# Register loads of table values in a graph network kernel: four numbers a load in place of 32

## The chip, the cores and the metric

The kernel runs on one core of one Trainium2 chip. The metric is the device time of one execution in microseconds (us), as the median of several runs. The engines are TensorE (PE; PEld is its weight load), VectorE (DVE), ScalarE (ACT), GpSimd (POOL) and SyncE (SP). A small q behind an engine's name (PEldq, ACTq, SPq) means its sequencer, which fetches the engine's instructions in order, waits for semaphores, and loads and computes registers.

## The reference

There are 3125 nodes with 256 features each and 50000 edges, sorted by destination. Three graph convolutions and one layer that keeps the 32 largest neighbour features use the same adjacency matrix:

```python
deg = segment_sum(ones, dst) + 1.0
dinv = rsqrt(deg)
def conv(x, W, b):
    xw = x @ W
    agg = segment_sum(xw[src] * (dinv[src] * dinv[dst])[:, None], dst)
    return agg + (dinv * dinv)[:, None] * xw + b
h = relu(conv(x, W1, b1))
h = relu(conv(h, W2, b2))
x = layernorm(x + conv(h, W3, b3))
h_sparse = maxk(x @ W_neigh, 32)
neigh = segment_sum(h_sparse[src], dst) / maximum(deg_in, 1)[:, None]
out = layernorm(x + x @ W_self + neigh)
```

## The kernel before, in words

The kernel first builds the dense adjacency matrix `AT` (how many edges go from source to destination, float16) in SBUF, and then does each of the four aggregations as dense matmuls against it (L1086 and L1096). The change lies in the first part alone, the count, which takes the first quarter of the time.

**The count.** Destinations are cut into `NW` = 158 windows of 20 nodes. Edges are cut into `NG` = 391 groups of 128. A step is one pair of a group and a window that the group touches; since the edges are sorted there are at most `NSTEP` = 548 steps. For each step DVE makes a one-hot of the key (L748, 128x500) and, for eight steps at once, one of the source's place in its tile (L745, 128x1000), and PE multiplies the two into a PSUM bank (L1057). A window is one bank; there are 8 banks, and a window reuses the bank of the window 8 before it.

**Which bank** a step adds to depends on the data, so it is read from a table, as are two more things. Each of three queues reads its own table with `values_load_multi_w_load_instructions`, which here becomes one TENSOR_LOAD of up to `LOADS` numbers into registers of that engine's sequencer:

- PE (L1049) reads `bank_at`, one number for each of the 548 steps, and uses it in the address of the matmul's output at L1057.
- ACT (L580) reads `ends_at`, one number for each of the 79 pairs of windows: after how many steps the pair is complete. ACT waits for that count (L585), copies the two banks to `AT` (L586), zeroes them (L591) and goes on to the next pair. Behind four of the pairs it issues three DMAs (L597).
- SP (L393) reads `gate_at`, one number for each of the 138 gates. A gate stands ahead of each four steps (`GATE` = 4): SP waits until as many banks are free as the number says (L398) and lets PE go on (L399).

**What holds the queues together.** DVE may be at most 8 steps ahead of PE (`RING` = 8, L743). PE waits at every step for DVE's one-hot, at every eighth for L745's, and at every fourth for SP's gate. ACT waits for PE's count, and SP for ACT's zeroing. The steps are spread unevenly: the number of destinations falls as the square root, so the first pair of windows has some 46 steps, and late pairs some four.

```python
            for j0 in range(0, NGATE, LOADS):
                n = min(LOADS, NGATE - j0)
                _, free = nc.values_load_multi_w_load_instructions(
                    gate_at[0:1, j0:j0 + n], engines=[mybir.EngineType.SP], min_val=1, max_val=NW,
```

The same form stands at L578 to L582 for ACT (every `LOADS` pairs) and at L1047 to L1051 for PE (every `LOADS` steps). After the count come the aggregations, which no part of the change touches.

Of the kernel before, what the change touches and what calls it, by code (L numbers as in the profile page):

```python
# [52 lines left out]
LOS = 8  # L53
LORING = 2
GATE = 4
LOADS = 32
NOWHERE = 32000
ROUND = 1.5 * 2 ** 23
BANK = 512
# [58 lines left out]
def gnn(nc, x, src, dst, w1, b1, w2, b2, w3, b3, wself, wneigh, out):  # L118
# [236 lines left out]
    with nc.Block() as block:  # L355

        @block.sync
        def _(sp):
# [31 lines left out]
            gate = sp.alloc_register("gate")  # L390
# [3 lines that stand above are left out]
# [172 lines left out]
        def _(act):  # L566
# [10 lines left out]
            for j in range(PAIRS_W):  # L577
                if j % LOADS == 0:  # L578
                    n = min(LOADS, PAIRS_W - j)
                    _, ends = nc.values_load_multi_w_load_instructions(  # L580
                        ends_at[0:1, j:j + n], engines=[mybir.EngineType.Activation], min_val=1,
                        max_val=NSTEP, skip_runtime_bounds_check_because="counts of steps, at least one")  # L582
                b = 2 * j % BANKS
                act.reg_alu(count, act.to_reg(ends[j % LOADS]), 1, ALU.max)
                act.wait_ge(s_cnt, count)  # L585
# [428 lines left out]
        def _(pe):  # L1014
# [31 lines left out]
            for s in range(NSTEP):  # L1046
                if s % LOADS == 0:  # L1047
                    n = min(LOADS, NSTEP - s)
# [237 lines left out]
```

## Time and profile before

| | |
|---|---|
| median of 3 runs | 898.95 us (898.33 to 900.18) |
| the profiled execution's own time | 896.05 us |
| its span from first to last instruction | 894.2 us |
| busy: PE, DVE, ACT | 806.3, 456.6, 215.5 us |
| mean granted TensorE clock | 0.966 |
| count: first and last matmul of L1057 | 26.36 us and some 236.8 us |

Times in rows are microseconds from the start of the span. In a row of the timeline the first number is the start, the second the time that the group of instructions takes, and the brackets hold the engine's idle time ahead of it and what ended that. The page's slices are 22.4 us wide each.

### The profile page before, as it was taken

To read this page: it belongs to the slowest core of one execution; us is meant where nothing else is said; L and a number is where in the kernel's file an instruction comes from. 1 tells how busy PE (TensorE), PEld (TensorE's weight loads), DVE (VectorE), ACT (ScalarE), POOL (GpSimd) and SP (SyncE) were. 2 spreads that over 40 slices of the span, in tenths; PEclk is the share of its full clock that TensorE was granted. 3 is DMA by queue.
4 is the path that set the end of the run, shared out by engine and by line. 5 is a ranking of instruction groups with operands and counts; after the bars stand their busy time and mean duration, and the time that the engine had idled before them with its cause. 6 is when DMAs were issued, how large, how long until landed. Compare 5 with 4: busy or idle time off the path is not lost.

```text
span 894.2 us, 15674 instructions
## 1 busy us (share of the span) xinstructions
PE 806.3 (90%) x5180; PEld 560.5 (63%) x5180; DVE 456.6 (51%) x1445; ACT 215.5 (24%) x315; POOL 65.4 (7%) x103
## 2 busy tenths in 40 slices
PE   3777778676599999999999999999999999999996
PEld 1344444332346455555645555998899989999996
DVE  7899999887663212121411122147668767333222
ACT  1036787988830011010100000001111111100000
POOL 2000000000200000000000000021332221111000
PEclk9999898987799999999999999999999999999999
DMA  7100000000100000023000003302122143123110
GB/s 173 43 1 0 1 1 5 7 6 2 29 0 24 6 24 24 23 63 81 25 6 24 23 23 86 88 7 70 36 70 65 33 112 103 41 53 96 45 45 23
DMA packets 38030, 35.45 MB, mean 40 GB/s; under 512 B 3856, under 2 KB 37900, under 8 KB 37975
## 3 DMA queue, kind: packets, MB, share of 16 engines
q1 hardware_dynamic: 37615, 34.25, 14.8%
q10 hardware_dynamic: 360, 0.47, 0.4%
q8 instruction: 34, 0.56, 0.3%
q14 instruction: 21, 0.17, 0.1%
HBM read 19.77 MB, written 14.46 MB: 38 GB/s over the span
## 4 chain that ended last, share of the span: by engine, by line
PE 69%; DVE 15%; issue 6%; ACT 6%; DMA 1%; ACTq 1%; POOL 1%; SPq 1%; DVEq 0%; POOLq 0%
PE P L1086 30%; PE P L1096 25%; DVE SX L748 8%; ACT AT L586 5%; PE P L1057 4%; PE P L1158 4%; PE P L1208 3%; DVE lohot L745 2%; PE P L1141 2%; ACT P L591 1%; ACTq L597 1%; PE P L1196 1%; DVE SX L920 1%; DVE SX L991 1%; DVE B L985 1%
## 5 line engine op out<-in xcount | busy, mean ns | idle before, releaser
L1096 PE MATMUL P<-SX,AT 125*125 125x256 f16 x2500 | 278.7, 273 | 1.1 <-DVE SX L920 1.1
L1096 PEld LDWEIGHTS P<-SX,AT 125*125 (+1 forms) x2500 | 274.0, 137 | 2.7 <-issue 1.4
L1086 PE MATMUL P<-AT,SX 125*128 (+2 forms) x1400 | 271.3, 353 | 0.0
L1086 PEld LDWEIGHTS P<-AT,SX 125*128 125x128 f16 x1400 | 128.1, 97 | 136.1 <-issue 1.9
L1057 PE MATMUL P<-SX,lohot 128*128 128x500 f16 x548 | 158.3, 440 | 54.4 <-DVE SX L748 26.8
L1057 PEld LDWEIGHTS P<-SX,lohot 128*128 128x128 f16 x548 | 80.0, 148 | 132.3 <-issue 109.3
L748 DVE TENSOR_SCALAR SX<-SX 128x500 f16<-128x500 f16 x548 | 151.8, 345 | 3.0 <-PE P L1057 0.8
L586 ACT ACTIVATE AT<-P 128x1000 f16<-128x1000 f32 x79 | 78.1, 993 | 63.0 <-PE P L1057 62.9
L852 DVE SCALAR_TENSOR_TENSOR SX<-P,tabs,SX 125x256 f16<-125x256 f32 (+1 forms) x50 | 20.9, 477 | 129.4 <-ACT SX L623 129.4
L623 ACT ACTIVATE SX<-P,tabs 125x256 f16<-125x256 f32 (+1 forms) x50 | 19.8, 474 | 242.1 <-PE P L1158 242.1
L591 ACT ACTIVATE P<-zero 128x1000 f32<-128x1000 f32 x75 | 75.5, 1007 | 6.9
L920 DVE SCALAR_TENSOR_TENSOR SX<-P,tabs,SX 125x256 f32<-125x256 f32 x50 | 21.8, 476 | 84.6 <-PE P L1096 76.4
L745 DVE TENSOR_TENSOR lohot<-SX 128x1000 f16<-128x1000 f16 x69 | 46.6, 676 | 20.7 <-PE P L1057 20.3
L862 DVE TENSOR_SCALAR SX<-P 128x1000 f16<-128x1000 f32 (+1 forms) x14 | 15.2, 1088 | 68.8 <-PE P L1086 42.1
L985 DVE MAX8 B<-SX 125x8 f32<-125x256 f32 x100 | 37.4, 414 | 9.6 <-ACT SX L649 9.3
L541 POOL TENSOR_TENSOR SX<-SX,B 125x1024 f32<-125x1024 f32 (+1 forms) x7 | 14.8, 2113 | 354.5 <-DMA SX<-in_x 354.5
L991 DVE MATCH_REPLACE8 SX<-B,SX 125x256 f32<-125x256 f32 x100 | 40.2, 408 | 0.0
L1208 PE MATMUL P<-W,DG 128*125 128x512 f16 x150 | 34.6, 379 | 1.0 <-DVE DG L961 1.0
L871 DVE TENSOR_TENSOR SX<-P,SX 128x1000 f16<-128x1000 f32 (+1 forms) x7 | 7.6, 1087 | 50.6 <-ACT SX L614 50.6
L664 ACT ACTIVATE SX<-SX 125x256 f16<-125x256 f32 (+1 forms) x25 | 9.6, 417 | 83.9 <-DVE SX L995 83.8
L914 DVE TENSOR_SCALAR SX<-SX,mv,rstd 125x256 f32<-125x256 f32 x50 | 18.7, 414 | 18.6 <-POOL rstd L535 18.6
L1208 PEld LDWEIGHTS P<-W,DG 128*125 128x125 f16 x150 | 20.0, 136 | 11.1 <-DVE DG L961 1.2
(116 smaller groups left out, 362.7 us busy)
## 6 DMA issues: line engine op xcount, KB each, us to landing
SX<-xparts SPq DMA_DIRECT2D x15, 448.0 KB
SX<-in_x SPq DMA_DIRECT2D x12, 448.0 KB
xparts<-SX SPq DMA_DIRECT2D x10, 448.0 KB
base<-SX SPq DMA_DIRECT2D x25, 112.0 KB
SX<-base SPq DMA_DIRECT2D x6, 448.0 KB
out<-SX SPq DMA_DIRECT2D x12, 224.0 KB
xparts<-SX SPq DMA_DIRECT2D x23, 112.0 KB
SX<-xparts SPq DMA_DIRECT2D x15, 52.0 KB
```

What stands on the lines that cost most here:

```text
L586: act.activation(ATt[:, :, 2 * WIN * j:2 * WIN * (j + 1)].rearrange("p t (b c) -> p b t c", b=2), P[:, b:b + 2, 0:KEYS].rearrange("p b (t ...
L591: act.activation(P[:, b:b + 2, 0:KEYS], zero32[:, :].unsqueeze(2).broadcast_to([128, 2, KEYS]), ACT.Copy).then_inc(s_free, 2)
L745: dve.tensor_tensor(lohot[:, s // LOS % LORING, 0:TR, :], iota_lo, steplo[:, s:s + LOS].unsqueeze(1).broadcast_to([128, TR, LOS]), ALU.is_ ...
L748: dve.tensor_scalar(keyhot[:, s % RING, :], iota_key, stepkey[:, s:s + 1], None, ALU.is_equal).then_inc(s_hots, 1)
L920: last = dve.scalar_tensor_tensor(ring_tile(k, j), P[0:TR, bank + j // 2, (j % 2) * D:(j % 2 + 1) * D], scale[:, bass.ds(t0 + j, 1)], ring ...
L985: dve.max(top8[0:TR, v, r, :], row).then_inc(s_topk, 1)
L991: dve.match_replace(neigh_left[v], top8[0:TR, v, r, :], row, GONE).then_inc(s_topk, 1)
L1057: pe.matmul(Pf[:, bass.ds(bank[s % LOADS], KEYS)], lohot[:, s // LOS % LORING, :, s % LOS], keyhot[:, s % RING, :], start=False, stop=True ...
L1086: last = pe.matmul(P[:, 2 * (k % 2) + h, 0:nt * TR], lhs, rhs, start=first and u == 0 and a == 0, stop=final and u == n - 1 and a == 1)
L1096: last = pe.matmul(P[0:TR, bank + j // 2, (j % 2) * D:(j % 2 + 1) * D], lhs, rhs, start=first and u == 0 and a == 0 and j % 2 == 0, stop=f ...
L1158: last = pe.matmul(P[0:TR, 6 + j // 2, (j % 2) * D:(j % 2 + 1) * D], hT[:, a, kt, j * TR:(j + 1) * TR], w, start=kt == 0 and (a, b) == PRO ...
L1208: last = pe.matmul(P[0:TR, 6 + slot2(k, j), :], x1T[:, slot2(k, j), a, h, :], W4p[h][b], start=h == 0 and (a, b) == PRODUCTS[0], stop=h == ...
```

## The change

One constant is changed, which sets how many numbers one register load brings in on each of the three queues:

```diff
 LORING = 2
 GATE = 4
-LOADS = 32
+LOADS = 4
 NOWHERE = 32000
```

The numbers read are the same, and so are the instructions of DVE and POOL. PE has 137 loads in place of 18 (17 of 32 numbers and one of 4), ACT 20 in place of 3 (32, 32 and 15 numbers), and SP 35 in place of 5 (four of 32 numbers and one of 10).

PE at the start of the count, with the first three loads of `bank_at`. Before (MATMUL is L1057, ISA computes its output address from the register):

```order
L1049 TENSOR_LOAD bank_at
L1057 ISA [waits step_lo_one_hots_ready,step_one_hots_ready,steps_may_go]
L1057 MATMUL P<-SX,lohot 128x500
L1057 ISA [waits step_one_hots_ready]
L1057 MATMUL P<-SX,lohot 128x500
L1057 ISA [waits step_one_hots_ready]
L1057 MATMUL P<-SX,lohot 128x500
L1057 ISA [waits step_one_hots_ready]
L1057 MATMUL P<-SX,lohot 128x500
L1057 ISA [waits step_one_hots_ready,steps_may_go]
L1057 MATMUL P<-SX,lohot 128x500
```

And now:

```order
L1049 TENSOR_LOAD bank_at
L1057 ISA [waits step_lo_one_hots_ready,step_one_hots_ready,steps_may_go]
L1057 MATMUL P<-SX,lohot 128x500
L1057 ISA [waits step_one_hots_ready]
L1057 MATMUL P<-SX,lohot 128x500
L1057 ISA [waits step_one_hots_ready]
L1057 MATMUL P<-SX,lohot 128x500
L1057 ISA [waits step_one_hots_ready]
L1057 MATMUL P<-SX,lohot 128x500
L1049 TENSOR_LOAD bank_at
L1057 ISA [waits step_one_hots_ready,steps_may_go]
L1057 MATMUL P<-SX,lohot 128x500
```

A load stands ahead of each wait for a gate, every four steps, where it stood ahead of every eighth gate.

ACT at the fourth and fifth pair of windows (DG holds the table `ends_at`). Before:

```order
L584 REGISTER_ALU
L586 ACTIVATE AT<-P 128x2x25x20 [waits step_counted]
L591 ACTIVATE P<-zero 128x2x500 [waits window_pair_evacuated]
L584 REGISTER_ALU
L586 ACTIVATE AT<-P 128x2x25x20 [waits step_counted]
```

And now:

```order
L584 REGISTER_ALU
L586 ACTIVATE AT<-P 128x2x25x20 [waits step_counted]
L591 ACTIVATE P<-zero 128x2x500 [waits window_pair_evacuated]
L580 TENSOR_LOAD DG
L584 REGISTER_ALU
L586 ACTIVATE AT<-P 128x2x25x20 [waits step_counted]
```

After every fourth pair a load stands between the zeroing and the next pair's copy; before, that was so after the 32nd and the 64th pair.

## Rows read from the trace of the kernel before

**Rows 1.** The page's slices, 40 over the span: DVE, ACT and clock

```profile
DVE  7899999887663212121411122147668767333222
ACT  1036787988830011010100000001111111100000
PEclk9999898987799999999999999999999999999999
```

**Rows 2.** The chain that ended last, 20 to 32 us (start, us, what)

```profile
23.73 2.06 SPq L393
26.36 3.98 PE P L1057 x9
```

**Rows 3.** Register loads by line and stretch: count, duration ns min/median/max, starts

```profile
L1049 PEldq TENSOR_LOAD <-bank_at x1: 2324/2324/2324, 23.8 to 23.8; - x1
L1049 PEldq TENSOR_LOAD <-bank_at x16: 2127/2132/2146, 36.0 to 218.1; - x16
L1049 PEldq TENSOR_LOAD <-bank_at x1: 335/335/335, 234.1 to 234.1; - x1
L580 ACTq TENSOR_LOAD <-DG x1: 1977/1977/1977, 139.2 to 139.2; - x1
L580 ACTq TENSOR_LOAD <-DG x1: 1635/1635/1635, 209.6 to 209.6; - x1
L393 SPq TENSOR_LOAD <-DG x1: 1877/1877/1877, 57.9 to 57.9; - x1
L393 SPq TENSOR_LOAD <-DG x1: 961/961/961, 217.6 to 217.6; - x1
```

**Rows 4.** DVE's timeline: the first instruction of a group of eight steps

```profile
38.85 0.68 DVE L745 TENSOR_TENSOR lohot<-SX 128x1000 f16<-128x1000 f16 x1 [0.36 <-PE P L1057]
...
67.07 0.68 DVE L745 TENSOR_TENSOR lohot<-SX 128x1000 f16<-128x1000 f16 x1
...
69.74 0.67 DVE L745 TENSOR_TENSOR lohot<-SX 128x1000 f16<-128x1000 f16 x1
...
72.90 0.68 DVE L745 TENSOR_TENSOR lohot<-SX 128x1000 f16<-128x1000 f16 x1 [0.42 <-PE P L1057]
...
118.44 0.68 DVE L745 TENSOR_TENSOR lohot<-SX 128x1000 f16<-128x1000 f16 x1 [0.36 <-PE P L1057]
```

**Rows 5.** PE's and its weight load's timeline, around three of PE's loads

```profile
72.43 0.72 PEld L1057 LDWEIGHTS P<-SX,lohot 128*128 128x128 f16 x4 [2.34 <-issue]
...
124.92 2.24 PE L1057 MATMUL P<-SX,lohot 128*128 128x500 f16 x8 [0.48 <-DVE SX L748]
129.08 2.13 PE L1057 MATMUL P<-SX,lohot 128*128 128x500 f16 x9 [1.92 <-DVE SX L748]
...
233.71 0.63 PEld L1057 LDWEIGHTS P<-SX,lohot 128*128 128x128 f16 x4 [1.39 <-issue]
...
233.72 1.07 PE L1057 MATMUL P<-SX,lohot 128*128 128x500 f16 x4 [0.96 <-SPq L399]
```

**Rows 6.** ACT's timeline: copies of pairs 23, 24, 28, 33 and 65, one zeroing

```profile
119.07 1.00 ACT L586 ACTIVATE AT<-P 128x1000 f16<-128x1000 f32 x1 [1.33 <-PE P L1057]
...
121.11 0.99 ACT L586 ACTIVATE AT<-P 128x1000 f16<-128x1000 f32 x1
...
129.97 1.00 ACT L586 ACTIVATE AT<-P 128x1000 f16<-128x1000 f32 x1 [0.71 <-PE P L1057]
...
139.14 1.01 ACT L591 ACTIVATE P<-zero 128x1000 f32<-128x1000 f32 x1
141.25 1.00 ACT L586 ACTIVATE AT<-P 128x1000 f16<-128x1000 f32 x1 [1.10 <-PE P L1057]
...
211.37 1.00 ACT L586 ACTIVATE AT<-P 128x1000 f16<-128x1000 f32 x1 [0.76 <-PE P L1057]
```

**Rows 7.** Stretches: us, busy PE, PEld, DVE, ACT, POOL, clock, DMA share, GB/s

```profile
38.70:42.10 3.40, 3.40 (x10) 1.42 (x9) 3.05 (x9) 0.00 (x0) 0.00 (x0) 0.50 0.03 5
...
110.40:141.10 30.70, 22.42 (x91) 12.70 (x90) 29.64 (x100) 26.43 (x28) 0.00 (x0) 1.00 0.00 1
```

## Prediction

> **What bounds the kernel now.** I read the page's slices first [rows 1]. DVE is 90% busy or more from the third slice to the seventh (45 to 156 us); ACT fills up behind it and stays at 80% or so to the eleventh. So the count has two stretches: up to about 130 us DVE sets the pace, then ACT. In both PE has time left over, yet the clock of PE falls in some slices.
>
> Then the chain that ended last, at the start of the count [rows 2]: for 2.06 us the whole count waits for a register load on SP, and PE's own, begun at the same time, takes 2.32 us [rows 3]. The first matmul starts at 26.36 us.
>
> Then the loads themselves [rows 3]. 16 of PE's take 2.13 us each, for 32 numbers. The last one brings in four numbers, which is just what every load will do after the change, and takes 0.335 us. ACT's took 1.98 us for 32 numbers and 1.64 us for 15; SP's 1.88 us for 32 and 0.96 us for ten.
>
> Then what waits for a load. While PE loads, DVE fills its ring of eight steps and stops. Undisturbed, DVE needs 2.67 us for eight steps (67.07 to 69.74 us [rows 4]). Behind the load at 70.0 us it sits idle for 0.42 us, and so behind the others, by 0.36 us or more. And ACT, from pair 23 on, has one pair after the other ready and is idle only behind loads (0.71, 1.10, 0.76 us [rows 6]) and behind DMAs that it issues itself.
>
> **The change, term by term.** I count how much earlier the copy of pair 28 (129.97 us, [rows 6]) starts, since from there ACT is the bound to the end of the count, and then what ACT gains behind it.
>
> *Price of a load of four.* 0.335 us on PE, from its own row [rows 3]. For ACT and SP no row has four numbers. The lower bound is PE's 0.335 us, the upper the line through the two rows of each engine: for SP (1.88 - 0.96) / 22 = 0.042 us a number, so 0.71 us for four, for ACT (1.98 - 1.64) / 17 = 0.020, so 1.41 us. I take 0.335 us for both, because 32 numbers cost nearly the same on all three (2.13, 1.98, 1.88 us), and because all the rows agree if a load fetches four numbers at a time and the leftover ones singly, each fetch about 0.26 us: 8 fetches for 32, 1 for 4 give (2.13 - 0.335) / 7 = 0.26 us a fetch; 15 is 3 fours and 3 singles, six fetches or 0.335 + 5 x 0.26 = 1.6 us against 1.64 us seen; ten is four fetches or 1.1 us against 0.96 us seen. That reading is an inference.
>
> *The start.* PE's first load falls from 2.32 to 0.335 us, a little more as three engines load at once (2.32 against 2.13 us). SP's falls from 2.06 us to about the same. Gain 1.8 us, all on the chain. With SP at its upper end it would be 1.3 us, since SP's gate then comes last.
>
> *DVE's stalls.* From 38.85 to 118.44 us [rows 4] DVE does 28 groups of eight steps in 79.59 us. At 2.67 us a group that is 74.76 us, so 4.83 us are stalls, behind seven loads. With the 0.36 us behind the load before it, 5.2 us. About 0.4 us of each is the load. In three of the cases, as at 38.7 us, the granted clock drops to 0.50 (the 1.2 GHz level) right behind the load [rows 7], while DVE has no free place in its ring, so that it is held to PE's pace at that clock (nine matmuls in 3.98 us at the start of the count, [rows 2]); that costs some 0.5 us more. The loads of four are the cover question here: do they fit into PE's slack? Four steps take PE at most 0.63 us of weight loads, plus the load, plus 0.21 us around it (a load of 2.13 us leaves the weight load idle for 2.34 us [rows 5]): 0.335 + 0.84 = 1.18 us, against 1.33 us in which DVE makes four one-hots. That holds even if the load overlapped with nothing; it does overlap, as the load at 234.1 us began while matmuls of the group at 233.72 us had still to run [rows 5]. So PE keeps up, about 0.3 us later than without loads, and the ring of eight steps (2.67 us) is never full. Both parts of the 5.2 us go. At the low end only the loads' own 0.4 us eight times, 3.2 us, and the half clock still costs its part. If this cover were gone (PE slower than 1.33 us for four steps), the whole stretch would go at PE's pace; that is a rival below.
>
> *The matmuls that pair 28 waits for.* They follow the load at 126.7 us. PE's group of eight that began at 124.92 us would have its successor 2.67 us later, at 127.59 us; it started at 129.08 us [rows 5]. 1.49 us, less the 0.3 us by which the new load makes PE late: gain 1.2 us.
>
> So the copy of pair 28 starts 1.8 + 5.2 + 1.2 = 8.2 us earlier. I checked that ACT can follow: pair 23 waits in the same way for a load (1.33 us idle [rows 6]), and from it to pair 28 ACT needs 129.97 - 119.07 - 0.71 = 10.19 us of work; pair 23 moves up by 1.8, by 4.5 of the stalls (all but the last) and by 1.3 us, 7.6 us, so with 0.71 us of idle gone pair 28 can move up by 8.3 us. The two bounds meet.
>
> *ACT behind that.* Its two own loads are on the path: the copies behind them start after 1.10 and 0.76 us idle [rows 6]. The load at 139.2 us runs beside the zeroing of 1.01 us and outlasts it by some 1.1 us. A load of four ends long before the zeroing does: hidden under it, while that cover is there, in all 18 places with a zeroing ahead; the 20th load has a copy of 1.0 us ahead of it. Gain 1.9 us.
>
> *SP.* 30 more loads. They stand between gates that open by banks freed once in some 2 us, so they end before the next is due. Where several gates open at once, SP passes four and then loads, 0.335 us, for 16 steps that PE needs 5 us for. Nothing.
>
> *All else.* The 166 added instructions issue from sequencers that wait at these places anyway, nothing; the count's end (sums, self loops) and the four aggregations behind it move up as they are.
>
> Sum: 1.8 + 5.2 + 1.2 + 1.9 = 10.1 us. The profiled execution, 896.05 us, would take 886.0 us; the median of the runs shown is 2.9 us above that execution, and from it I forecast 898.95 - 10.1 = **888.9 us**.
>
> **The rivals.**
>
> *Dearer loads, smaller gain.* If a load of four took 0.58 us, without overlap, four steps would take PE 0.58 + 0.84 = 1.42 us, the pace of now (79.59 us for 56 times four steps). The terms of 5.2 and 1.2 us would be gone, and 1.5 us at the start and 1.9 us on ACT would be left: 895.5 us. Against it: PE's row says 0.335 us [rows 3]. 3%. The Trainium skill, DMA: Bandwidth & Descriptors, section Latency and other measured facts, gives register loads a floor of about 600 ns and says that they are unrolled by four to spread it; by that an estimate is 1.44 us for four steps and about 897 us. The trace has a load below that floor.
>
> *Slower: a load costs mostly by the piece.* If PE's loads of four took 0.71 us, as SP's line has it, four steps would take up to 0.71 + 0.84 = 1.55 us. The point from which it decides is some 0.6 us, just above the case before. At 0.71 us the 70 fours up to pair 28 would add 70 x 0.13 = 9 us; less 1.3 at the start and 1.9 on ACT, 6 us slower: 905 us. For it: the lines of SP and ACT. Against it: PE's row. 3%.
>
> *ACT's loads stay long.* At 1.41 us a load would outlast the zeroing: the one of 1.98 us left ACT idle for 1.10 us, so exposed is the load less 0.88 us, 0.53 us. 13 of them lie behind pair 23: 7 us. Net 10.1 - 7 = 3 us faster, 896 us. For it: ACT's two rows lie near each other. Against it: the reading by fetches. 4%.
>
> *The clock.* PE gets 2.4 GHz in stretches such as 110.4 to 141.1 us, at 91 matmuls in 30.7 us, and 1.2 GHz in short ones that mostly begin behind a load [rows 7]. If the many small gaps made it stay at the low level, a matmul of 500 columns would take 0.42 us against 0.355 us a step of now, and the 280 steps up to pair 28 would take 18 us more: less the gains at the start and on ACT, about 913 us. Against it: the long stretch at full clock had the same density of matmuls, and at half clock PE is busy all the time (3.40 of 3.40 us), behind which the clock rose each time. 3%.
>
> *No change.* Another wait takes the place, for example banks or gates that come too late so that ACT ends when it did: 898.9 us. The gaps that ACT has are behind loads, which speaks against it. 3%.
>
> **How the numbers follow.** My forecast has 84%. Its own range: low end of the gain 1.3 + 3.2 + 1.0 + 0.8 = 6.3 us, so 892.7 us; high end 10.1 us and 0.7 us of start at half clock [rows 2] that might shorten, 888.1 us, and runs of this kernel scatter by some 1 us and more to either side. That gives 886.5 to 893 us; the rivals beyond it hold 16%, so that is also the range. Faster by over 0.2% (1.8 us, about what a measurement of this kernel can tell from no change): 84 + 3 + 4, less something for the edges, 90%; within 0.2%: 4%; slower: 3 + 3, 6%.
>
> **What would show it.** In the profile of the changed kernel: PE's 137 loads at 0.33 us, ACT's 20 and SP's 35 below 0.5 us; the first matmul at 24.5 us; DVE without idle time behind L745 up to 120 us; pair 28's copy at 121.8 us; ACT's idle time gone but for its own DMAs; the count's last matmul near 226.7 us. It would be wrong if loads of four take over 0.58 us on PE or over 0.88 us on ACT, if the clock at 30 to 120 us is below 0.9, or if DVE is without idle time and the count ends no earlier.

## The result

| | before | changed |
|---|---|---|
| median of 4 runs | 898.64 us (895.84 to 900.18) | 886.31 us (885.86 to 886.49) |
| the profiled execution's own time | 896.05 us | 886.14 us |
| copy of pair 28 starts | 129.97 us | 121.49 us |
| count's last matmul starts | 236.43 us | 226.73 us |

The ratio is 0.9859, with a 95% interval of 0.9831 to 0.9888: the change gains 12.3 us between the medians, and 9.9 us between the two profiled executions. The forecast was a gain of 10.1 us, 888.9 us, with a range down to 886.5 us. The measured median lies 0.2 us below that range. Both kernels have some runs that are 3 us or so longer than the rest (called long runs below); the kernel before has them far more often.

The page's slices of the changed kernel (22.1 us wide), which answer to [rows 1]: DVE, ACT and the clock.

```profile
DVE  7999999877642222213212211167677867233222
ACT  1046898988801001101000000001111111000000
PEclk9899999987899999999999999999999999999998
```

DVE is now at 90% or more from the second slice to the seventh. The loads of the changed kernel, which answer to [rows 3] (count, then minimum, median and maximum in ns):

```profile
L1049 PEldq TENSOR_LOAD <-bank_at x137: 325/331/523, 23.8 to 224.5; - x137
L580 ACTq TENSOR_LOAD <-DG x20: 303/308/707, 23.7 to 225.0; - x20
L393 SPq TENSOR_LOAD <-DG x35: 293/298/500, 23.7 to 223.9; - x35
```

All three queues pay about 0.3 us for four numbers. The chain at the start of the count, which answers to [rows 2]:

```profile
23.73 0.50 SPq L393
24.56 3.98 PE P L1057 x9
```

The first matmul starts 1.80 us earlier (26.36 to 24.56 us). The nine matmuls still take 3.98 us: the low clock at the start is there as before. DVE's waits from 24 to 125 us (us in total, times, longest) have only the one at the start:

```profile
DVE lohot L745 <- PE P L1057: 1.5, 1, 1.5
```

In the kernel before, the same view up to 130 us had ten waits and 6.7 us. And the clock, in a stretch that answers to [rows 7]:

```profile
29.70:149.10 119.40, 97.81 (x357) 49.63 (x355) 118.83 (x403) 77.35 (x79) 0.00 (x0) 1.00 0.02 2
```

For 119 us the granted clock is 1.00, where the kernel before had five stretches of 3.4 us at 0.50 up to 110 us. Behind 149 us, where ACT sets the pace, the clock still falls to 0.50 several times in the changed kernel, as it did before: the mean granted clock is 0.85 from 149.1 to 226.7 us, and it was 0.82 from 141.1 to 236.4 us in the kernel before. ACT's timeline, which answers to [rows 6]:

```profile
121.49 0.99 ACT L586 ACTIVATE AT<-P 128x1000 f16<-128x1000 f32 x1
...
184.71 2.70 ACTq L597 DMA_DIRECT2D sums<-AT  x3
187.53 1.00 ACT L586 ACTIVATE AT<-P 128x1000 f16<-128x1000 f32 x1 [1.84 <-PE P L1057]
```

Pair 28's copy has no idle time ahead of it. What is left are ACT's own three DMA issues, behind pair 57 here; their idle time is put down to PE, but PE had long been done.

### The profile page after: what moved, and what is told of

It reads as the page before. It is cut to its first block, busy times and chain, and to the rows that moved or that the text cites. A ratio compares the mean times of both kernels' runs of the same rounds, so it can differ in the third digit from the quotient of the medians.

```text
span 884.0 us, 15840 instructions
## 1 busy us (share of the span) xinstructions
PE 804.2 (91%) x5180; PEld 558.4 (63%) x5180; DVE 456.2 (52%) x1445; ACT 215.7 (24%) x315; POOL 65.4 (7%) x103
## 4 chain that ended last, share of the span: by engine, by line
PE 69%; DVE 17%; ACT 6%; issue 5%; ACTq 1%; POOL 1%; SPq 0%; DMA 0%; DVEq 0%; POOLq 0%
PE P L1086 30%; PE P L1096 26%; DVE SX L748 9%; ACT AT L586 4%; PE P L1158 4%; PE P L1208 3%; DVE lohot L745 3%; PE P L1057 2%; PE P L1141 2%; ACT P L591 1%; ACTq L597 1%; PE P L1196 1%; DVE SX L920 1%; DVE SX L991 1%; DVE B L985 1%
## 5 line engine op out<-in xcount | busy, mean ns | idle before, releaser
L1096 PEld LDWEIGHTS P<-SX,AT 125*125 (+1 forms) x2500 | 274.0, 137 | 2.7 <-issue 1.4
L1086 PE MATMUL P<-AT,SX 125*128 (+2 forms) x1400 | 271.4, 353 | 0.0
L1086 PEld LDWEIGHTS P<-AT,SX 125*128 125x128 f16 x1400 | 128.1, 97 | 136.3 <-issue 2.1
L1057 PE MATMUL P<-SX,lohot 128*128 128x500 f16 x548 | 157.3, 420 | 45.7 <-SPq L399 23.1
L1057 PEld LDWEIGHTS P<-SX,lohot 128*128 128x128 f16 x548 | 78.0, 146 | 124.6 <-issue 103.4
```

The costliest lines, as they stand in the source:

```text
L1057: pe.matmul(Pf[:, bass.ds(bank[s % LOADS], KEYS)], lohot[:, s // LOS % LORING, :, s % LOS], keyhot[:, s % RING, :], start=False, stop=True ...
L1086: last = pe.matmul(P[:, 2 * (k % 2) + h, 0:nt * TR], lhs, rhs, start=first and u == 0 and a == 0, stop=final and u == n - 1 and a == 1)
L1096: last = pe.matmul(P[0:TR, bank + j // 2, (j % 2) * D:(j % 2 + 1) * D], lhs, rhs, start=first and u == 0 and a == 0 and j % 2 == 0, stop=f ...
```

## The experiments

There were sixteen runs, three of them of unchanged copies. The first question was whether the terms of the sum are right, the second whether the price of a load goes by fetches (four numbers at once, leftover ones singly), and the third why the medians differ by more than the profiles do. In this table, times inside the program are of each kernel's one profile; the ratio is to the kernel before on the same chip, with its 95% interval.

| kernel | numbers a load: PE, ACT, SP | first matmul | pair 28 | last matmul of the count | median | ratio |
|---|---|---|---|---|---|---|
| before | 32, 32, 32 | 26.36 | 129.97 | 236.43 | 898.64 | |
| changed | 4, 4, 4 | 24.56 | 121.49 | 226.73 | 886.31 | 0.9859 (0.9831 to 0.9888) |
| e1_before_again | 32, 32, 32 | 26.47 | 129.60 | 236.60 | 897.35 | 0.9989 (0.9972 to 1.0005) |
| e2_pe4 | 4, 32, 32 | 26.34 | 123.31 | 229.73 | 889.70 | 0.9903 (0.9880 to 0.9925) |
| e3_act_sp4 | 32, 4, 4 | 26.56 | 130.57 | 236.87 | 897.42 | 0.9987 (0.9972 to 1.0002) |
| e4_loads2 | 2, 2, 2 | 25.03 | 154.37 | 269.69 | 930.91 | 1.0349 (1.0322 to 1.0377) |
| e5_after_again | 4, 4, 4 | 24.73 | 121.52 | 227.30 | 886.75 | 0.9873 (0.9849 to 0.9898) |
| e8_loads8 | 8, 8, 8 | 25.18 | 122.14 | 227.41 | 886.77 | 0.9876 (0.9851 to 0.9901) |
| e9_loads16 | 16, 16, 16 | 25.30 | 122.36 | 229.35 | 889.54 | 0.9914 (0.9888 to 0.9941) |
| e10_loads6 | 6, 6, 6 | 25.32 | 127.19 | 235.69 | 896.99 (one run) | |
| e11_late32 | 4, then 32; 4; 4 | 24.79 | 123.37 | 228.61 | 889.14 | 0.9897 (0.9872 to 0.9923) |
| e12_early32 | 32, then 4; 4; 4 | 26.99 | 127.87 | 233.08 | 893.82 | 0.9954 (0.9937 to 0.9970) |

### The sum taken apart: e2, e3, e11, e12

For e2 and e3 the constant was split into one for each queue:

```diff
-LOADS = 32
+LOADS = 4
+ACT_LOADS = 32
+SP_LOADS = 32
```

e2 has it so; e3 has 32, 4 and 4. 

> Four numbers a load on PE alone; ACT and SP keep 32. Theory (the sum of my prediction taken apart): DVE's stalls of 5.2 us and the 1.2 us ahead of pair 28 go; at the start SP's load of 2.06 us is still there, so the first matmul moves from 26.36 to some 26.1 us only; ACT's two own loads stay. Gain 6.6 us against a profile of before with 896.05 us, count's last matmul start at 229.8 us. If the scatter of before goes with PE's loads as well (theory A), the runs agree within 1 us and the median gains 9 us. Rival: ACT or SP holds the count and PE's loads are covered, then the gain is below 2 us.

> Four numbers a load on ACT and SP, 32 on PE. Theory: only ACT's own two loads go, 1.9 us; nothing at the start, where PE's load of 2.32 us is as long as SP's; DVE's stalls stay at 0.36 us or more behind each load. Gain 1.9 us, some 0.5 less if PE, still late behind its loads, holds ACT up instead. The scatter of before stays. Rival, that the gates (SP) were what held PE up: gain above 5 us.

PE alone brings the last matmul to 229.73 us, 6.7 us earlier against 6.6 us expected. The first matmul stays where it was, and what it waits for is the load on SP, as PE's timeline of e2 says:

```profile
26.34 3.96 PE L1059 MATMUL P<-SX,lohot 128*128 128x500 f16 x9 [1.93 <-SPq L401]
```

e2's median is 8.9 us below that of the kernel before on the same chip, its profiled run 7.0 us below that of the kernel before (896.05 to 889.09 us). Its runs do not agree within 1 us but lie between 888.2 and 892.1 us.

e3 is a miss: 1.9 us were expected, and neither its profile nor its ratio shows a gain that can be told from none. The stretch from pair 28 to the last matmul of the count takes 106.5 us in the kernel before, 106.3 us in e3, 106.4 us in e2 and 105.2 us in the changed kernel. So with short loads on PE ACT's loads are worth 1.2 us (e2 against the changed kernel). In e3 the idle time ahead of pairs 33 and 65 is gone, but ahead of pair 35 ACT stands idle for 0.40 us, waiting for PE, and the last eight steps of the count meet a fall of PE's clock:

```profile
233.59 1.66 PE L1059 MATMUL P<-SX,lohot 128*128 128x500 f16 x4 [0.96 <-SPq L401]
235.61 1.86 PE L1059 MATMUL P<-SX,lohot 128*128 128x500 f16 x4 [0.36 <-SPq L401]
```

Such a group of four takes 1.07 us in the kernel before. Up to the copy of pair 70 e3 is 0.7 us faster from pair 28 on (93.4 us in the kernel before, 92.7 us in e3, 92.2 us in the changed kernel); the rest is lost behind it.

e11 and e12 change the size on PE at step 256:

```diff
-                if s % LOADS == 0:
-                    n = min(LOADS, NSTEP - s)
+                size = 32 if s >= 256 else LOADS
+                if s % size == 0:
+                    n = min(size, NSTEP - s)
```

(`s < 256` in e12.) 

> The changed kernel, but PE loads 32 numbers at a time from step 256 on (ten loads, among them the one of four at the end). It tells the stretch that DVE paces from the one that ACT paces. Theory: DVE's stalls and the start stay gone; pair 28, behind the load at step 288, is 1.2 to 1.5 us later than in the changed kernel, and behind it nothing is lost, as PE has time left: count's last matmul start at 228 to 228.5 us. Rival, PE's loads cost 0.4 us or more each in the second stretch too: 230 us or later. On the scatter: if loads of 32 late in the count are what makes the slow level (3 us above the lowest runs) more frequent, half of these runs have it; with four numbers it was 2 of 10.

> The opposite: PE loads 32 numbers at a time up to step 255 (eight loads), four behind it; ACT and SP four. Theory: the start stays as it was, 26.4 us, DVE stalls behind seven loads, 4 to 5 us; gained against the kernel before are the matmuls ahead of pair 28, 1.2 us, one stall of 0.4 us, and ACT's loads, 1.2 to 1.9 us: count's last matmul start at 232.8 to 233.8 us, some 3 us before 236.4 us. On the scatter: a fifth of the runs or fewer on the slow level if late loads make it, half if early ones do.

e11: pair 28 is 1.9 us later than in the changed kernel (1.2 to 1.5 us were expected), and so is the last matmul of the count (226.73 to 228.61 us). Behind pair 28 seven long loads of PE cost nothing: the stretch takes 105.2 us, the same as with loads of four. In the stretch that ACT paces PE's loads are covered, and ACT's loads of four bring their 1.2 us there with PE's long loads too. It is thus not PE's long loads behind pair 28 that took most of the 1.2 us away in e3. e12: the last matmul is at 233.08 us, inside the range expected; long loads up to step 255 alone cost 6.4 of the 9.7 us.

### The price of a load: e4, e8, e9, e10

All are the constant alone (`LOADS = 2`, 8, 16, 6).

> Two numbers a load on all three queues, 274 loads on PE. It tests the cover (four steps of PE in 1.33 us) and the price by fetches. If a load of two costs one fetch like one of four (0.33 us), four steps take PE 1.3 to 1.7 us, by how much the load overlaps: between 886 and about 905 us. If leftover numbers are fetched singly (0.08 + 2 x 0.26 = 0.59 us), four steps take PE 2.0 to 2.2 us, above the 1.33 us of DVE and the 1.42 us of before, and the count lasts 137 x 2.0 to 2.2 = 274 to 300 us: 945 to 975 us. Rival, a price in proportion to the numbers (0.17 us for two): 886 us.

> Eight numbers a load on all three queues. By fetches of four a load takes 0.08 + 2 x 0.26 = 0.6 us on PE, 69 of them. Eight steps then take PE at most 0.6 + 0.21 + 8 x 0.21 = 2.5 us against DVE's 2.67 us, so PE keeps up, and ACT's load of 0.6 us is under the zeroing of 1.0 us: the same time as with four numbers but for 0.25 us at the start, 886 to 887 us. Rival, that the stops of PE and not the load itself bring the clock down: half clock returns at 30 to 120 us and it is 1 to 3 us slower than four numbers.

> 16 numbers a load on all three queues. By fetches of four a load takes 0.08 + 4 x 0.26 = 1.1 us on PE, twice in 10.67 us of DVE. DVE's ring holds 2.67 us, so PE can be 1.1 us late without stopping DVE: no idle time behind L745 except where the clock is low. The start costs 0.8 us more than with four numbers, ACT's loads (1.1 us) outlast the zeroing by 0.1 to 0.2 us, five times. Expected 887.5 to 888.5 us. If PE's low clock at 30 to 120 us comes from its stops of 2 us alone, there is none of it here; if from any stop above some 1 us, it is back.

> Six numbers a load, for the price by fetches alone: loads of six start at places that are not a multiple of four every second time. If a load fetches a four and two singles, PE's loads take 0.08 + 3 x 0.25 = 0.8 us throughout; if the place matters, two lengths show, 0.8 us and up to 0.08 + 6 x 0.23 = 1.5 us. A price in proportion to the numbers gives 0.45 us. The time lies between 887 and 920 us.

PE's loads in e4, from a view of a stretch at 60 us:

```profile
L1049 PEldq TENSOR_LOAD <-bank_at x3: 532/532/536, 59.8 to 61.6; - x3
```

Two numbers take 0.53 us, more than four (0.33 us). In e8 and in e9:

```profile
L1049 PEldq TENSOR_LOAD <-bank_at x69: 331/590/781, 24.1 to 225.1; - x69
```

```profile
L1049 PEldq TENSOR_LOAD <-bank_at x35: 331/1104/1715, 23.7 to 226.7; - x35
```

Eight take 0.59 us and 16 take 1.10 us: 0.256 us for each four on top of 0.08 us. In e10 two neighbouring loads of six:

```profile
L1049 PEldq TENSOR_LOAD <-bank_at x1: 1474/1474/1474, 59.9 to 59.9; - x1
```

```profile
L1049 PEldq TENSOR_LOAD <-bank_at x1: 817/817/817, 62.4 to 62.4; - x1
```

Six numbers take 0.82 us where the load starts at a multiple of four, and 1.47 us where it doesn't. That is one fetch of four and two singles (0.08 + 0.26 + 2 x 0.23 = 0.80 us), against six singles (0.08 + 6 x 0.23 = 1.46 us). The prediction's reading, fours and leftover singles, is borne out, and the place of the first number counts as well. The one run of e10, 896.99 us, is of the long kind: its column sums take 2.45 us, at the low clock.

e4 is the slower rival of the prediction made real, too many loads of too high a price: 3.5% slower. It came out better than expected (930.9 against 945 to 975 us): four steps take PE less than the 2.0 to 2.2 us that I had put, as its load overlaps with matmuls. DVE's waits for PE in e4 between 25 and 155 us:

```profile
DVE lohot L745 <- PE P L1057: 13.4, 36, 1.7
DVE SX L748 <- PE P L1057: 8.2, 37, 0.4
```

The 548 steps take 244.7 us, 0.89 us for two: the load of 0.53 us and 0.36 us beside it. An estimate from that for four steps with one load of 0.33 us is 0.33 + 2 x 0.36 = 1.05 us, against 1.33 us of DVE: the slack is wider than the 1.18 us that I bounded it with. e8 is at the changed kernel's time, as expected. e9 is 1 to 2 us above what I expected: pair 28 is 0.9 us later, and behind it the stretch takes 107.0 us, not 105.2 us. Two of ACT's loads outlast its zeroing there: it stands idle for 0.32 us behind one of 1.20 us, and for 0.75 us behind the last one, whose 15 numbers take 1.64 us. The other 0.7 us or so are not traced.

For the clock in the first stretch e9 is the telling one, with stops of 1.1 us:

```profile
29.00:120.00 91.00, 70.77 (x278) 39.15 (x276) 91.00 (x308) 51.55 (x52) 0.00 (x0) 1.00 0.00 1
```

and e12, with stops of 2.1 us, over a similar stretch:

```profile
29.00:100.00 71.00, 56.26 (x206) 29.88 (x204) 68.23 (x227) 29.27 (x30) 0.00 (x0) 0.90 0.00 1
```

From 31 to 120 us the clock stays at 1.00 with 2, 4, 6, 8 and 16 numbers a load and falls with 32. But not every long load brings it down: in e11 the clock is 1.00 from 100 to 145 us, behind loads of 2.13 us at 109.0, 120.1 and 131.2 us too.

### Where the other 2 us are: e1, e5, e16, e7, e14

e1, e5 and e16 are unchanged copies of the two kernels.

> The kernel before once more, unchanged, to see where its runs differ from each other (895.84 to 900.18 us) when those of the changed kernel do not (885.86 to 886.49 us). Theory A, the clock behind loads: the runs differ in how often PE's granted clock falls to the low level right behind a load of 32 numbers, so a longer run has a lower mean clock, and a profile of one with 900 us has its last matmul of the count near 240 us, not 236.4 us, with the aggregations no longer than 647 us. Theory B, the scatter has nothing to do with the loads: the count ends at 236 to 237 us in every profile, and what differs lies behind it. Under both the median is 896 to 900 us.

The profile of e1 is of a run of 899.9 us, 3.9 us longer than the one that the prediction was made from, and its count ends at the same place. The two part just behind it. PE's timeline of the kernel before, and POOL's:

```profile
236.64 1.38 PE L1065 MATMUL P<-one,sums 75*125 75x1 f16 x22
```

```profile
238.33 4.22 POOL L526 TENSOR_TENSOR tabs<-tabs 125x3 f32<-125x3 f32 x2 [231.66 <-DVE tabs L779]
```

The same two of e1:

```profile
237.02 2.45 PE L1065 MATMUL P<-one,sums 75*125 75x1 f16 x22
...
246.93 13.25 PE L1086 MATMUL P<-AT,SX 125*128 125x500 f16 x48 [1.29 <-DVE SX L793]
```

```profile
239.77 6.45 POOL L526 TENSOR_TENSOR tabs<-tabs 125x3 f32<-125x3 f32 x3 [233.10 <-DVE tabs L779]
```

The 22 column sums at the end of the count give the degrees. In e1 PE runs them at a granted clock of 0.50, and they take 2.45 us, not 1.38 us. POOL's powers of the degrees begin 1.4 us later, and PE waits 1.29 us for an operand in its first aggregation. And the low clock goes on into that aggregation:

```profile
236.50:252.80 16.30, 11.01 (x46) 5.47 (x45) 10.22 (x25) 11.14 (x25) 6.45 (x3) 0.50 0.12 37
```

In the kernel before the clock is 1.00 at the sums, and at 0.50 only behind them:

```profile
240.10:246.90 6.80, 3.70 (x12) 1.56 (x13) 5.49 (x14) 5.03 (x13) 3.48 (x2) 0.50 0.07 12
```

The first two aggregations take 322.0 us, not 318.5 us: 3.5 us more, of which 1.3 us are the wait for the operand. The low clock can be the rest: the aggregation spends 9.0 us at it (243.8 to 252.8 us), not 3.4 us. So Theory A is wrong and Theory B holds: what differs lies behind the count.

> The changed kernel once more, unchanged. Four runs of it lay within 0.6 us (885.86 to 886.49), and 36 of the kernel before, taken in two sittings, within 6.3 us (895.5 to 901.8). Theory C: the narrow spread was chance; the clock's fall at the end of the count comes at another place of the program in each run, so more runs of the changed kernel scatter over 4 us or more above 885.9, the median is 887 to 889 us, and the gain of medians comes down to the 10 us of my sum. Theory D: with no load that stops PE the count is in step with itself in every run, the spread stays below 2 us, the median at 886.3 us, and 2.3 us of the gain are the scatter of before that is gone.

The changed kernel has such runs too: on the spread Theory C is right, on the median, 886.75 us, Theory D. Six more of it gave 885.88, 886.04, 886.13, 887.38, 889.32 and 889.83 us, and the profile is of the one with 889.83 us:

```profile
227.72 2.45 PE L1065 MATMUL P<-one,sums 75*125 75x1 f16 x22
...
234.32 1.83 PE L1086 MATMUL P<-AT,SX 125*128 125x500 f16 x4
237.62 16.44 PE L1086 MATMUL P<-AT,SX 125*128 125x500 f16 x64 [1.47 <-DVE SX L793]
```

It is the same picture as in e1: the first 68 matmuls of L1086 take 19.7 us, where the profile of the changed kernel at 886.14 us has 16.3 us.

The sums need not be slow for such a start. In e4's profile they run at full clock, yet the clock is at 0.50 from 274.0 to 284.0 us, and the first 68 matmuls of L1086 take 19.1 us:

```profile
269.90 1.38 PE L1065 MATMUL P<-one,sums 75*125 75x1 f16 x22
...
276.00 1.83 PE L1086 MATMUL P<-AT,SX 125*128 125x500 f16 x4
278.74 16.36 PE L1086 MATMUL P<-AT,SX 125*128 125x500 f16 x64 [0.91 <-DVE SX L793]
```

That run took 931.15 us, 2.4 us more than the fastest of e4. Run by run of like kind the gain is 9.9 us (896.05 to 886.14) and 10.1 us (899.9 to 889.83).

> The changed kernel a third time, beside the three others. Ten runs so far: eight at 885.9 to 887.4, two at 889.3 and 889.8 us. Theory: the same two levels, a fifth to a third of the runs on the upper one, median 886.0 to 887.5 us. If half of them are on the upper one, as in the kernel before, the gain of medians is 10 us and the 12.3 us of the first sitting were chance.

Five more: 885.99, 886.41, 886.49, 886.86 and 887.12 us; median 886.49 us, ratio 0.9864 (0.9847 to 0.9882). In all, 2 of 15 runs of the changed kernel are above 888 us. Of the 86 runs of the kernel before taken with these experiments 50 are above 898 us. The share of long runs does differ. It goes with PE's loads: e3, with 32 on PE alone, had six of 12 runs above 898 us, as the kernel before, while e2, with four on PE alone, had two of six more than 3 us above its fastest.

To test the cause I kept PE busy up to the sums. Theory E in the texts below is that a run is some 3 us longer when PE's clock is at its low level while the column sums run and the first aggregation starts. In e14 and e13, on the kernel before and on the changed one:

```diff
+                if s >= 448:
+                    pe.matmul(Pf[:, bass.ds(bank[s % LOADS], KEYS)], zero_w[:, :], keyhot[:, s % RING, :],
+                              start=False, stop=True, skip_group_check=True)
```

> The same second matmul in the last 100 steps of the kernel before. Theory E: its runs, more than half of them at 898 us or more so far, now lie at 895 to 897.5 us, median 896.2 us: the median gains 2.5 us while the lowest stays. Rival: half of the runs are still at 898 us or more, and the scatter of the kernel before has another cause.

Twelve runs lie between 896.06 and 897.65 us, none above 898 us, with 10 of 17 of the kernel before on the same chip above it; the median is 896.87 us, ratio 0.9984 (0.9973 to 0.9995). The clock is 1.00 from 163.6 us up to and over the sums, which take 1.38 us:

```profile
238.41 1.38 PE L1070 MATMUL P<-one,sums 75*125 75x1 f16 x22
```

So in the kernel before the long runs hang on PE's clock around the end of the count. Which part of it costs the time, at the sums or in the aggregation behind them, e14 does not separate; e1 has both, and e4 the second alone.

> The changed kernel, with a second matmul in each of the last 100 steps that multiplies the same one-hots by weights of zero into the same bank; it adds nothing to the result, but keeps PE busy to the end of the count. Theory E: a run is 3 us longer when PE's clock is at its low level while the 22 column sums at the end of the count run (2.45 us, not 1.38 us) and the first aggregation starts. Then these runs are gone here: all within 1.5 us, lowest 885.9, median 886.2 us. If the two matmuls per step (0.42 us) are too much for PE in the stretch that ACT paces (2.02 us for four to five steps), 1 to 3 us slower, spread narrow all the same. Rival: the long runs come from elsewhere; then one run in four is still at 889 us or more.

This one does not fit: four runs at 886.8 to 887.6 us, but two at 890.4 and 891.2 us; median 887.31 us, ratio 0.9888 (0.9867 to 0.9910). Its profile is of a short run, so what the two long ones did isn't seen; their mean granted clocks, 0.991 and 0.981, are no lower than those of the four others (0.982 to 0.990), but for 0.001. Two matmuls a step fill PE nearly whole there, and it costs 0.8 us in all against e16 on the same chip.

> The kernel before with the same ten matmuls. The profile with 899.9 us lost 3.5 us behind the count: its 22 column sums took 2.45 us, not 1.38 us, at 1.2 GHz, the powers of the degrees began 1.4 us later, and the aggregations began at the low clock. The filling can only mend the last part. Expected median 896.5 to 897.5 us, against 897 to 899 us, with the lowest runs at 894 us. Rival as for the changed kernel: no gain.

e7 adds ten matmuls in PE's idle time behind the 22 sums:

```diff
+                if b == NT:
+                    for _ in range(10):
+                        pe.matmul(P[0:TR, DB + 1, 0:CW], sums[:, 0:TR], sums[:, 0:CW], start=True, stop=True)
                 pe.wait_ge(s_sums[SUMS.index(a)], 16 * 3)
```

Its median is 896.35 us, but three of its 12 runs are above 899 us and the ratio is 0.9991 (0.9973 to 1.0009), where 10 of 17 runs of the kernel before on that chip were above 898 us: whether it helps is open. On the changed kernel it brings nothing:

> The changed kernel with ten matmuls of 500 columns added on PE (into a bank that is free, results unused), between the first 22 column sums and the wait for the last sums' DMA, where PE is idle for 5.7 us. If the clock at the start of the aggregations is what differs from run to run, PE comes out of them at full clock more often: the first 68 matmuls of L1086 take 14 to 15 us, not 16.3 us, the median gains 1 to 2 us on the changed kernel and the spread narrows. Rival, that the degrees on POOL and the operands on ACT and DVE set the start and not PE's clock: no gain. If the ten last longer than 5.7 us: up to 1 us slower.

The median is 886.69 us (ratio 0.9876), beside 886.75 us of e5, and the first 68 matmuls of L1086 take 16.3 us as before. With 18 such matmuls and the zero weights of e13 together:

> As e13_after_zero, and 18 matmuls of 500 columns (results unused) between the first 22 column sums and the wait for the last sums' DMA, 4 us at full clock of 5.7 us idle. Theory E: the aggregations then begin at full clock, where the changed kernel spends its first 3.6 us at 1.2 GHz, half of it lost: 1.5 to 1.8 us, median 884.5 us. Rival: POOL and ACT set this start and PE's clock is not on the path: 886.2 us.

The median is 887.21 us (ratio 0.9876), 0.7 us above e16. PE's timeline of e15:

```profile
228.84 3.99 PE L1070 MATMUL P<-sums 75*125 75x500 f16 x18
233.78 0.33 PE L1073 MATMUL P<-one,sums 75*125 75x1 f16 x3 [0.95 <-DMA sums<-AT]
233.97 1.01 PE L1094 MATMUL P<-AT,SX 125*128 125x500 f16 x4
235.80 15.39 PE L1094 MATMUL P<-AT,SX 125*128 125x500 f16 x64 [0.82 <-DVE SX L795]
```

The first four matmuls now run at full clock (1.01 us, 1.83 us in e5), and then PE waits 0.82 us for an operand from DVE: for these first matmuls the rival holds, and the operands set the start. None of these beats the changed kernel.

## Why the prediction was right and wrong

Term by term, against the profile that it was made from:

| term | forecast | measured | from |
|---|---|---|---|
| start | 1.8 us | 1.80 us | first matmul, 26.36 to 24.56 us |
| DVE's stalls and the matmuls ahead of pair 28 | 5.2 + 1.2 = 6.4 us | 6.68 us | pair 28, 8.48 us less the start |
| ACT's own loads | 1.9 us | 1.22 us | last matmul of the count, 9.70 us less 8.48 us |
| sum | 10.1 us | 9.70 us; 9.91 us of the whole time | |

- *Price of a load of four*: 0.335 us was taken, 0.331, 0.308 and 0.298 us came. The upper ends, from lines through two rows of SP and ACT, were wrong, since a load of 15 or 10 numbers has singles in it; the reading by fetches was right, but for a single at some 0.23 us and not 0.26 us.
- *Cover on PE*: right; DVE has no stall after the start.
- *The half clock behind loads*: I took it that it would go with the stops. Up to 149 us it did, and e4, e8, e9 and e12 show that in this stretch it hangs on stops of 2.1 us, not on those of 1.1 us or less. In the stretch that ACT paces it still falls (a mean of 0.85).
- *ACT's own loads*: mis-sized, 1.22 us for 1.9 us. In the changed kernel both idle times are gone, but ACT's three DMA issues ahead of pair 58 take 2.70 us where they took 2.22 us, and one zeroing starts 0.33 us late.
- *SP*: its loads cost nothing beyond the start, where e2 shows them to be worth all of the 1.8 us as long as PE's is short.
- **The step that failed** is the last: from the sum to the median. I took 2.9 us, the distance of the profiled execution from the median, as fixed, and a scatter of some 1 us. The profile was of a short run of the kernel before, at the low end of a scatter of 6 us that I had not looked for. More than half of that kernel's runs are 2 us longer than it or more; by e1 and e14 that comes from PE's low clock around the end of the count. Of the changed kernel's runs 2 in 15 are as much longer than its profile. So the medians are 12.3 us apart, and a sum that is right to 0.4 us gave a median 2.6 us too high and a range that ended 0.2 us above it. My own 886.0 us for the profiled execution lay below that range, and it came within 0.2 us of the changed kernel's profiled execution.
- The rivals all fell: dearer loads, a load that costs mostly by the piece, long loads on ACT, a clock that stays low, and no change. In the rival of long loads on ACT, 14 and not 13 of its loads lie behind pair 23; it changes nothing in the forecast.
- The Trainium skill, DMA: Bandwidth & Descriptors, section Latency and other measured facts, gives a floor of about 600 ns for register loads. The loads of four in these traces, 0.30 to 0.33 us, are below it, and the measurement decides.

What stays open is why long runs are so much more frequent when PE loads 32 numbers. e11 (late loads of 32) had no long run in five and e12 (early ones) two in twelve, so neither half of the count does it alone; and e13's two long runs, with the same second matmul that took the long runs away in e14, may have a further cause. The clock has several falls behind 140 us in both kernels, so where the sums and the first aggregation lie among them may matter; no run tests that.

## What to carry to other kernels

A register load stops its queue for as long as it takes, and its price goes by fetches: read tables in small loads, four numbers at a place that is a multiple of four, spread over the work, so that each stop fits into the slack of a ring or under an instruction that still runs. Here stops of 0.6 us, far below the 2.67 us that the ring holds, cost nothing behind the start; one of 2.1 us on PE left DVE idle for some 0.4 us, and at times the clock fell behind it. And before a sum is taken from one profile, ask where in the scatter of the runs that profile lies: when the range of three runs is as wide as the effect of a term, the scatter may have a cause of its own that the change alters.

## What the runs showed of the hardware

- A TENSOR_LOAD of n numbers from SBUF took on PE 0.33 us for 4, 0.59 for 8, 1.10 for 16, 2.13 for 32, but 0.53 for 2, and 0.82 or 1.47 us for 6, by where it starts. Two numbers cost more than four. SP and ACT are 7 to 10% cheaper (0.298 and 0.308 us for four).
- Three engines that load at the same moment take longer each: 0.50 to 0.52 us for the first load of four on SP and PE, and 0.71 us on ACT.
- PE's clock fell to its low level between 31 and 120 us only in kernels in which PE stopped for 2.1 us, with the same matmuls in between; it stayed at 1.00 in the ones with 1.1 us or less, and in e10 with 1.47 us. Not each such stop was followed by a fall: those in e11 at 109.0, 120.1 and 131.2 us were not.
- Tiny matmuls feel the clock too: 22 of one column took 1.38 us at full clock and 2.45 us at the low level. In e1 an operand behind them came 1.3 us late, and with a low clock in the first aggregation the run became 3.9 us longer.
